# Moving the next batch's input layer norm on VectorE behind the seventh head pair of the current batch

## What was changed

`x_norm` leaves the head of DVE's loop body. It now runs one batch ahead: in the prologue for batch 1, and in iteration b for batch b+2, both times when pair `hp == X_NORM_AT == 6` is done (the seventh pair), that is behind post point 14 and ahead of the post points of pair 7. As `xa` has one buffer, a wait on `x_transposed` is added, so that PE has transposed the batch before. DVE's loop now runs 6 times instead of 7, and its last iteration is written out in straight code behind it, because it has no following batch. The programs of PE, ACT, POOL and SP are the same as before.

```diff
@@ -247,6 +247,7 @@
         BEHIND = 3, 15
+        X_NORM_AT = 6
@@ -744,6 +745,8 @@
                 dve.wait_ge(xs_loaded, at(i, 16, 16))
+                if i[0] is not None or i[1]:
+                    dve.wait_ge(x_transposed, at(i, C, 0))
                 moments(did, in_order, lambda t: xs[:, t, :], stats_a, mv_a, vare_a, rstd_a, newton_a)
@@ -983,6 +986,8 @@
                 if hp + 1 < HP:
                     heads((None, 0), hp + 1)
                     reciprocals((None, 0), 2 * hp + 3)
+                if hp == X_NORM_AT:
+                    x_norm((None, 1))
@@ -1007,21 +1012,26 @@
-            with dve.Fori(0, B - 1) as b:
-                x_norm((b, 1))
-                post((b, 0), 0)
-                k_evac((b, 1), 0)
-                heads((b, 1), 0)
-                reciprocals((b, 1), 1)
+            def iteration(a, p, following):
+                post(p, 0)
+                k_evac(a, 0)
+                heads(a, 0)
+                reciprocals(a, 1)
                 for hp in range(HP):
                     if hp + 1 < HP:
-                        heads((b, 1), hp + 1, (b, 0))
-                    post((b, 0), 2 * hp + 1)
+                        heads(a, hp + 1, p)
+                    post(p, 2 * hp + 1)
                     if hp + 1 < HP:
-                        reciprocals((b, 1), 2 * hp + 3)
-                    post((b, 0), 2 * hp + 2)
-                post((b, 0), POINTS - 1)
+                        reciprocals(a, 2 * hp + 3)
+                    post(p, 2 * hp + 2)
+                    if hp == X_NORM_AT and following is not None:
+                        x_norm(following)
+                post(p, POINTS - 1)
+
+            with dve.Fori(0, B - 2) as b:
+                iteration((b, 1), (b, 0), (b, 2))
+            iteration((None, B - 1), (None, B - 2), None)
```

## What the kernel has to compute

```python
    x = L0_attn_x
    x = x + _layernorm(_L0_attn_ref(_layernorm(x, axis=-1), ...), axis=-1)
    x = x + _layernorm(_L0_ffn_ref(_layernorm(x, axis=-1), ...), axis=-1)
    x = x + _layernorm(_L1_attn_ref(_layernorm(x, axis=-1), ...), axis=-1)
    x = x + _layernorm(_L1_ffn_ref(_layernorm(x, axis=-1), ...), axis=-1)
```

## Baseline

| | |
|---|---|
| time, median of 3 runs | 2499.14 us (2496.32 to 2499.89) |
| span of the profiled execution, first to last instruction | 2494.8 us |
| median less that span | 4.3 us |
| mean granted clock of PE, share of full speed | 0.966 |
| PE busy | 92% of the span |
| DVE busy | 47% |
| ACT busy | 33% |
| POOL busy | 34% |

### Its profile

The page is one execution under the profiler, slowest core; times in us unless marked ns, Lnnn a source line. Parts: engine busy times, 40 slices in busy tenths (PEclk is TensorE's granted clock), DMA queues, the critical chain, the costliest instruction groups (busy, mean ns, idle before and its releaser), DMA issues.

```text
span 2494.8 us, 38620 instructions
## 1 busy us (share of the span) xinstructions
PE 2304.8 (92%) x11988; PEld 1694.1 (68%) x11988; DVE 1177.7 (47%) x4191; ACT 814.3 (33%) x2104; POOL 836.6 (34%) x952
## 2 busy tenths in 40 slices
PE   7998988988998998998998989889999999999997
PEld 3555655655655655555555656579999999999854
DVE  3455665665655655655755752412222222222246
ACT  3634434534534534534534511111111111111110
POOL 3317417417407407417317350322222222222200
PEclk9999989999999999999999999989999999999999
DMA  9100002001001000000000040058777777777522
GB/s 324 58 1 18 1 18 76 8 17 40 9 9 34 9 9 23 9 12 24 9 13 17 9 161 17 12 182 255 238 250 246 237 256 237 249 247 236 169 93 93
DMA packets 99385, 244.79 MB, mean 98 GB/s; under 512 B 20532, under 2 KB 76051, under 8 KB 90976
## 3 DMA queue, kind: packets, MB, share of 16 engines
q1 hardware_dynamic: 73184, 224.34, 25.5%
q0 software_dynamic: 26112, 19.55, 4.8%
HBM read 194.23 MB, written 87.91 MB: 113 GB/s over the span
## 4 chain that ended last, share of the span: by engine, by line
PE 79%; DVE 13%; issue 4%; ACT 2%; DMA 1%; DVEq 0%; SPq 0%; ACTq 0%
PE bank L1456 17%; PE bank L1469 9%; PE bank L1196 8%; PE bank L1250 6%; PE bank L1397 6%; PE bank L1160 5%; PE bank L1240 5%; PE bank L1174 4%; PE bank L1180 4%; PE bank L1406 3%; PE bank L1224 3%; DVE stats L707 2%; PE bank L1263 2%; ACT prob L562 1%; DVE newton L721 1%
## 5 line engine op out<-in xcount | busy, mean ns | idle before, releaser
L478 POOL TENSOR_TENSOR prob<-prob,rsum 128x128 f32<-128x128 f32 (+3 forms) x512 | 360.9, 736 | 778.1 <-ACT prob L562 664.2
L1456 PE MATMUL bank<-pT,big_w 128*128 128x160 f32 x3072 | 440.6, 300 | 0.7 <-DVE pT L1041 0.7
L1456 PEld LDWEIGHTS bank<-pT,big_w 128*128 128x128 f32 x3072 | 425.0, 191 | 1.5 <-issue 0.8
L524 POOL DMA_INDIRECT acc<-qT,token_e x128 | 184.4, 1440 | 545.9 <-ACT qT L677 475.1
L770 DVE CUSTOM_DVE_ANT_0 prob<-bank,dist 128x512 f32<-128x512 f32 (+3 forms) x512 | 229.4, 488 | 287.9 <-PE bank L1196 285.3
L483 POOL DMA_INDIRECT disp<-send,slot x288 | 282.9, 982 | 198.7 <-DVE slot L971 113.9
L1196 PE MATMUL bank<-kpad,qT 128*128 128x512 f32 (+3 forms) x1024 | 300.6, 437 | 13.6 <-DVE rawmax L770 13.6
L562 ACT ACTIVATE prob<-prob,negmax 128x512 f32<-128x512 f32 (+3 forms) x512 | 280.4, 550 | 90.2 <-DVE negmax L776 90.2
L1196 PEld LDWEIGHTS bank<-kpad,qT 128*128 128x128 f32 x1024 | 170.0, 190 | 153.7 <-issue 77.8
L1224 PE MATMUL bank<-ident,prob 128*128 128x128 f32 x1280 | 181.7, 291 | 60.8 <-ACT pT L536 36.9
L670 ACT ACTIVATE pT<-bank 128x480 f32<-128x480 f32 x128 | 73.0, 570 | 496.5 <-PE bank L1456 496.5
(11 more groups left out here) (177 smaller groups left out, 2781.2 us busy)
## 6 DMA issues: line engine op xcount, KB each, us to landing
big_w<-ew SPq DMA_DIRECT2D x64, 1536.0 KB, 7.1
big_w<-ew SPq DMA_DIRECT2D x64, 768.0 KB, 6.0
disp<-send SPq DMA_DIRECT2D x1, 10272.0 KB, 33.7
xT<-disp SPq DMA_DIRECT2D x64, 160.5 KB
disp<-send,slot POOLq DMA_INDIRECT x288
xs<-x SPq DMA_DIRECT2D x8, 512.0 KB, 4.3
x<-x SPq DMA_DIRECT2D x8, 512.0 KB, 3.6
x_d<-x SPq DMA_DIRECT2D x8, 512.0 KB, 2.6
```

Of the source, the lines that this page charges most:

```text
L478: i = g.tensor_tensor(pr, pr, rsum[:, n, t:t + 1].to_broadcast([P, COLS[t]]), ALU.mult)
L1456: i = mm(bank[2 * half + 1 - part][:, q * CAP:(q + 1) * CAP], w1[:, c, f * P:(f + 1) * P], xbT[:, c], start=(c == 0), stop=(c == C - 1), s ...
```

## Forecast, written ahead of the run

PE, busy 92% of the span, was taken as the bound, idling for DVE's late norm at six boundaries. Savings of 21.8, 16.9 and 1.0 us, 39.7 in all, gave 2455.1 us of span, 2459.4 as median, forecast 2460; range 2449 to 2477.

## On the chip

The edit saved 1.4% of the run time.

The changed kernel takes 2461.66 us (median of 4 runs, 2460.4 to 2463.88) against 2499.05 us before (4 runs). The ratio is 0.9855, with a 95% interval of 0.984 to 0.987: 1.45% faster; the forecast was 2460 us. The profiled span is 2458.7 us, 36.1 us less than the 2494.8 of before, where the sum had said 39.7.

What follows compares the result with a forecast made beforehand.

Steps and rivals of the forecast that it cites:

- the sum: Whole kernel: 39.7 us saved and 0 added, from idle time, slow clock and overlap at six loop boundaries.
- Idle time at the boundary: Six loop boundaries: PE's wait for DVE's xa before the transposes would go, saving 21.8 us in total.
- Slow clock: Six stretches from first transpose to first scores would return to 15.61 us each at full clock, saving 16.9 us.
- Rival (a): Boundary: PE's remaining short waits keep the clock slow, so only 22.8 us are saved, 2476 us; chance 10%.
- Overlap: Six boundaries: transposes would start 0.16 us before the projection's modelled end, saving 1.0 us in total.
- the drift: Rest of each loop iteration: same work takes varying time with PE's clock; allowed -11 to +9 us over six.
- The norm behind the seventh pair: DVE at pair 7: waits for logits and rank matmuls would cover the moved 6.04 us norm; cost 0 us.
- Chain from the projection to the scores: Behind the boundary: DVE's bias add and key copy would finish 0.92 us before PE's scores; cost 0 us.
- PE's branch: Loop boundary: PE's own branch would cost 0 us, its 3.9 us lead being longer than DVE's 2.92 us stall.
- Rival (b): Boundary: PE's branch stalls, losing 17.5 us of gain, 2477 us, or 2494 us with slow clock; chance 8%.
- Prologue: Prologue: one norm moved ahead of setup steps, covered by a 7.95 us DVE wait; cost 0 us, 6 at worst.

Runs made afterwards that it cites:

- e2: Against the loop-form-only run (e1): all seven DVE iterations written out, no DVE branch, norm still at the head; 2459.61 us, ratio 0.9851 to the kernel before.
- e1: Against the kernel before: only DVE's loop form changed (6 loop runs, seventh iteration written out), norm still at the head; 2491.15 us, ratio 0.9975.
- e7: Against the changed kernel: norm placed behind pair hp = 7, between post points 16 and 17; 2513.76 us, ratio 1.0059 to the kernel before.
- e4: Against the changed kernel: statistics and reciprocal square root of the moved norm computed twice; 2472.22 us, ratio 0.9901 to the kernel before.
- e6: Against the changed kernel: norm placed behind pair hp = 3 instead of hp = 6; 2493.57 us, ratio 0.9976 to the kernel before.
- e5: Against the changed kernel: norm placed behind pair hp = 1 instead of hp = 6, prologue included; 2470.15 us, ratio 0.9887 to the kernel before.
- e3: Against the changed kernel: only the norm's statistics stay behind the seventh pair, root and scaling at the iteration's head; 2465.57 us, ratio 0.987 to the kernel before.

## Afterwards

### Why the prediction was right

**Idle time at the boundary, 21.8 us.** It went entirely; PE's waits for `xa` are gone from the loop. e2 adds what the prediction had only half seen. It named the branch and the norm as what stands between `slot` and `xa`, but not that they are interchangeable: DVE's 2.92 us of branch and its norm of 5.8 us made one overrun. Moving the norm is one of two cures.

**Slow clock, 16.9 us.** The six stretches now sum to 93.7 us instead of 110.55, which is the forecast to a tenth. That the clock followed the idle time and not the place is shown by e1 (one boundary cured, its clock with it), by e2, and by e7, where a wait of 5.77 us elsewhere brought it back. Rival (a), that the short waits of 0.84 and 0.74 us would keep it low, is refuted.

**Overlap, 1.0 us, and the time between the stretches.** The overlap came: the transposes start 0.16 us before the projection's modelled end at each of the six boundaries. It is hidden in the total by the rest of the iteration. From the first scores to the next boundary, without the wait there, the seven iterations took 1144.07 us before and 1145.63 after, the overlap already taken off. Shortest and longest of them, before and then after:

```profile
365.66:527.36 161.70, 147.22 (x723) 97.26 (x721) 97.72 (x352) 76.42 (x215) 76.59 (x96) 0.98 0.11 39
1104.45:1269.34 164.89, 151.52 (x723) 100.14 (x721) 97.75 (x353) 76.40 (x215) 76.63 (x96) 0.95 0.05 17
```
```profile
179.42:342.05 162.63, 148.60 (x724) 98.38 (x722) 101.43 (x367) 76.29 (x215) 76.89 (x96) 0.97 0.05 14
1074.78:1239.74 164.96, 151.48 (x724) 100.37 (x723) 101.08 (x367) 76.41 (x215) 76.76 (x96) 0.95 0.05 17
```

The longer ones have the lower granted clock. This is the drift that the prediction allowed for with -11 to +9 us; without the overlap it came to +2.6. That is 2.6 of the 3.6 us that are missing from the sum of 39.7. The remaining 1.0 us lies outside of the loop: its first scores start 0.75 us later (179.42 against 178.67), and what is behind it is some 0.2 us longer. Of the 0.75, 0.65 were there at the first scores of the program already (32.67 against 32.02), ahead of anything that the change touches. In the ten experiments, whose programs are the same up to there, these start at 31.18 to 32.87 us, so this part is scatter from run to run.

**The norm behind the seventh pair, 0 us.** Right, with the cost of it a little too high: from the end of `send` at 320.38 to the end of `xa` at 325.82 it takes 5.4 us, not 6.04. That alone would have left nothing where the cover had been 5.42 us. That 0.67 and 0.69 us were left even at the two shortest places is luck in part: from the end of `send` to `nlmax` it is now 6.1 to 7.7 us, where it had been 5.4 to 7.7, which the prediction did not foresee. Its 0 us did not hang on that, since `valid` still waits 1.0 us behind it. e4 shows that the cover has an end. e6 and e7 show what the cover was worth.

**Chain from the projection to the scores, 0 us.** Right: 0.93 us in hand, 0.92 forecast.

**PE's branch, 0 us.** Right, but not for the reason given, that PE's lead covers a stall. The sequencers of PE and of DVE at the first loop boundary of the changed kernel (line, instruction, count, duration in ns, start in us; `FUSED_REGOPS` of the loop's line is its first step of an iteration, as it stands ahead of the first one too):

```profile
L1376 PEldq COMPARE_BRANCH  x1: 234/234/234, 338.3 to 338.3; - x1
L1376 PEldq FUSED_REGOPS  x1: 50/50/50, 338.6 to 338.6; - x1
```
```profile
L1032 DVEq COMPARE_BRANCH  x1: 74/74/74, 336.9 to 336.9; - x1
L1032 DVEq FUSED_REGOPS  x1: 70/70/70, 339.9 to 339.9; - x1
```

The sequencer branches at 338.3, 3.9 us ahead of the projection's end, and no idle time shows before the transposes. Rival (b) is refuted here. By the Trainium skill (Runtime: NRT & Kernel Launch, Instruction fetch mechanics) a taken branch to a target outside the instruction window stalls; the traces agree for DVE, 2.99 us, and e1 and e2 show that the stall goes with the branch. For PE there is no stall to hide: its sequencer is at work on the next iteration 0.1 us behind the end of its branch, where DVE's needs 2.9 us. So it is at all six boundaries, and the trace of before shows the same, though the prediction took its lead of 3.9 us for the reason. Why PE's branch is so much cheaper than DVE's, no run was made to show.

**Prologue, 0 us.** Right at pair 6. e5 shows that it was less safe than it looked: the prediction checked the load of the loop's iterations against the norm, and for the prologue only the cover. At pair 1 the load is what ends last, and costs 8.5 us.

### What to carry to other kernels

When an engine's late result holds up the bound engine, look at everything between the last thing that it did in time and the result. Here a loop branch of 2.9 us and a norm of 5.8 us stood in a row, either could be removed, and removing both gave nothing more. Count the granted clock behind a wait of PE as part of the wait's price, and read it from stretches with equal work. A step on an engine that is half idle is free only where that engine waits for longer than the step takes: the same norm was free behind pairs 1 and 6 of the loop, cost some 30 us behind pair 3, and made the kernel slower than before behind pair 7.

### What the runs showed of the hardware

PE's clock did not respond to the length of a wait alone. Behind waits of 3.5 to 3.7 us the stretch of 15.61 us grew by 1.5 to 4.0 us (before and e1), behind waits of 0.33 us it never did (e2), and behind five waits of 1.12 to 1.24 us it did once, by 1.7 us (e3). Behind six waits of 1.71 us the 32 matmuls kept their 7.17 us (e4), behind six of 5.8 us they never did (e7). Iterations with equal work differ by up to 3.2 us (161.70 to 164.89 before), nearly as much as the 3.6 us by which the sum was off, and it is the matmuls' busy time that differs (147.22 and 151.52 us).

The price of a loop branch differs by engine. From the branch to the sequencer's next step it was 2.7 to 3.0 us on DVE and 0.1 to 0.3 us on PE, ACT, POOL and SP, in the trace of before and in that of the changed kernel. The recorded instructions from one branch to the next are 695 on DVE, 1680 on PE (weight loads included), 310 on ACT, 166 on POOL and 18 on SP, so the longest of them is not the one that stalls; no run varied these lengths.
